# Delta-rule stage: gates of the first head pair by TensorE, another order of products, decays in the scan

### Which function is being tuned?

```python
g = jnp.cumsum(g.reshape(b, h, n, chunk), axis=-1)
decay = jnp.tril(jnp.exp(jnp.tril(g[..., :, None] - g[..., None, :])))
tri = jnp.tril(jnp.einsum('bhnck,bhndk->bhncd', k_beta, k) * decay, -1)
Tm = jsl.solve_triangular(eye + tri, jnp.broadcast_to(eye, tri.shape), lower=True)
v_new = Tm @ v_beta
k_cum = Tm @ (k_beta * jnp.exp(g)[..., None])
def step(S, inp):
    q_i, k_i, v_i, kc_i, g_i, dm_i = inp
    attn = jnp.where(keep_low, q_i @ jnp.swapaxes(k_i, -1, -2) * dm_i, 0.0)
    v_n = v_i - kc_i @ S
    out = q_i * jnp.exp(g_i)[..., None] @ S + attn @ v_n
    g_last = g_i[..., -1]
    S = S * jnp.exp(g_last)[..., None, None] + jnp.einsum('bhck,bhcv->bhkv', k_i * jnp.exp(g_last[..., None] - g_i)[..., None], v_n)
    return (S, out)
```

### Which lines change?

Five edits. (1) The gates of the first pair no longer come by a transfer: while the gate rows are at hand, sixteen matmuls of one identity column, broadcast over 64 columns, with the gate rows spread them in bank `B_[0]`, and VectorE does the mask and the shift that GpSimd did. (2) GpSimd clears `V2` in VectorE's place; for the first pair it does the key scales ahead of the exponents of the second pair and the gate weights. (3) TensorE multiplies values and keys with the inverse first, then makes the query products; VectorE's attention rows and query norms follow the new values. Two waits move with this to the next users of the bank. (4) The decays of pair `f` are made in step 4 of the round in which the keys of `f` are made, not at the end of the round before. (5) For the first pair they are made in step 0.

```diff
                     for i in range(HALF):
                         last = nc.tensor.transpose(bk[1][i][:, 0:GR], gs[:, i, :], ident[0:GR, 0:GR])
                     last.then_inc(gpe, 1)
+                    for e in E2:
+                        for t in range(TPS):
+                            row = t * H + e
+                            for c in range(CPT):
+                                last = nc.tensor.matmul(bk[0][1][c * CK:(c + 1) * CK, (e * TPS + t) * CK:(e * TPS + t + 1) * CK],
+                                                        ident[0:GR, row:row + 1].broadcast_to([GR, CK]), gs[:, 0, c * CK:(c + 1) * CK],
+                                                        start=True, stop=True)
+                    last.then_inc(gsel_mm, 1)
                     pe.wait_ge(gact, 3)
...
                 sp.wait_ge(gates_out, 2 * 16)
-                gates_in(0)
...
-                exponents(0)
+                for e in E2:
+                    last = nc.gpsimd.memset(V2[e][:, :, :, :], 0.0)
+                last.then_inc(v2_zero, 1)
                 for q in range(-1, PAIRS):
                     f = q + 1
                     if has(f):
                         prepare(f)
+                    if f == 0:
+                        key_scales(0)
                     if has(f + 1):
                         exponents(f + 1)
                     if has(f):
                         gate_weights(f)
-                        key_scales(f)
+                        if f > 0:
+                            key_scales(f)
...
                     if n == 0:
                         keys_first(f, 0)
                         keys_first(f, 1)
+                        if f == 0:
+                            decays(0, 0)
+                            decays(0, 1)
...
                     if n == 4:
-                        if f == 0:
-                            decays(0, 0)
-                            decays(0, 1)
                         keys_to_state(f, 1)
+                        if f > 0:
+                            decays(f, 0)
+                            decays(f, 1)
+                            nc.scalar.activation(warm[:, :], mhalf[:, 0:1], ACT.Silu)
...
-                    if has(f + 1):
-                        decays(f + 1, 0)
-                        decays(f + 1, 1)
-                        nc.scalar.activation(warm[:, :], mhalf[:, 0:1], ACT.Silu)
...
                 for e in E2:
-                    for c in range(CPT):
-                        nc.vector.memset(V2[e][rows(1 - c), :, c, :], 0.0)
+                    dve.wait_ge(gsel_mm, 1)
+                    nc.vector.tensor_tensor(gb[e][0][:, :, :], chunks(B_[0], e), wide(maskc), ALU.add).then_inc(gbl_done[e], 1)
+                for e in E2:
+                    dve.wait_ge(gbl_done[e], 1)
+                    nc.vector.tensor_tensor(gb[e][0][:, :, :], gb[e][0][:, :, :], spread(G_, 0, e)[:, :, 0:CK], ALU.add).then_inc(gbm_done[e], 1)
...
-                    if has(f):
-                        for e in E2:
-                            attention_rows(f, e)
-                            query_norms(f, e)
...
                     if has(f):
                         new_values(f, 0)
                         new_values(f, 1)
+                        for e in E2:
+                            attention_rows(f, e)
+                            query_norms(f, e)
...
                     i = t // 2
                     ge(pe, kc_done[i], f)
+                    ge(pe, at_done[i], f)
+                    ge(pe, ssq_done[i], f)
...
                     if has(f):
-                        query_gram(f, 0)
-                        query_gram(f, 1)
                         for e in E2:
                             pe.wait_ge(u_done[e], widened(f))
                             pe.wait_ge(vv_done[e], f + 1)
...
                         for e in E2:
-                            pe.wait_ge(at_done[e], f + 1)
-                            pe.wait_ge(ssq_done[e], f + 1)
                             for t in range(TPS):
                                 last = nc.tensor.matmul(A_[e][:, t * P:(t + 1) * P], KE[e][:, t, :], Uw[e][:, t, :], start=True, stop=True)
                             last.then_inc(kc_mm[e], 1)
+                        query_gram(f, 0)
+                        query_gram(f, 1)
```

More of the change, by code:

```diff
@@ L1078, in delta_rule @@
         Wq4 = W_qkvz.rearrange("(c p) n -> p c n", p=P)
-        gchain, gact, gpe, gdve, gates_out, egl_in = (sem(n) for n in ("gate_dve", "gate_act", "gate_pe", "gate_rows",
-                                                                       "gates_out", "egl_in"))
+        gchain, gact, gpe, gdve, gates_out, egl_in, gsel_mm, v2_zero = (sem(n) for n in (
+            "gate_dve", "gate_act", "gate_pe", "gate_rows", "gates_out", "egl_in", "gsel_mm", "v2_zero"))
         HIDDEN = ffn[0].shape[0]
@@ L1435, in exponents @@
                     for e in E2:
-                        pool.wait_ge(gb_in[e][f % 2], CPT * 16 * (f // 2 + 1))
+                        pool.wait_ge(gb_in[e][f % 2], CPT * 16 * ((f + 1) // 2))
                         nc.gpsimd.tensor_tensor(gb[e][f % 2][:, :, :], gb[e][f % 2][:, :, :], wide(maskc), ALU.add).then_inc(gbl_done[e], 1)
@@ L1723, in _ @@
                             act.wait_ge(vnc_done[e], f + 1)
+                            if f == 0:
+                                act.wait_ge(v2_zero, 1)
                             nc.scalar.copy(V2[e][rows(0), 0, 0, :], VV[e][rows(0), 0, :]).then_inc(kc_done[e], 1)
@@ L1942, in _ @@
                                     dve.wait_ge(vnc_done[e], q + 1)
+                                    dve.wait_ge(v2_zero, 1)
                                 nc.vector.scalar_tensor_tensor(V2[e][rows(c), t % 2, c, :], A_[e][rows(c), 0:DK], cneg[q % 2][rows(c), e, t:t + 1],
@@ L2127, in weights_across @@
                     ge(pe, tw_out, i - 1)
+                    if i < 2:
+                        pe.wait_ge(at_done[i], PAIRS)
+                        pe.wait_ge(ssq_done[i], PAIRS)
                     for j, (src, _) in enumerate(tern_cuts[4 * i:4 * i + 4]):
```

### What does the profiler show before the change?

The page is one execution under the profiler, slowest core; times in us unless marked ns, Lnnn a source line. Parts: engine busy times, 40 slices in busy tenths (PEclk is TensorE's granted clock), DMA queues, the critical chain, the costliest instruction groups (busy, mean ns, idle before and its releaser), DMA issues. The chain is left out here.

```text
span 494.5 us, 10634 instructions; the slowest of 8 cores (488.8 to 494.5 us)
## 1 busy us (share of the span) xinstructions
PE 408.1 (83%) x4128; PEld 325.9 (66%) x4128; DVE 332.8 (67%) x811; ACT 216.7 (44%) x509; POOL 132.0 (27%) x213
## 2 busy tenths in 40 slices
PE   3689999974989668439899899989998999974890
PEld 1347777753656457328899789868887898952460
DVE  7467877865798627416577897899679974453443
ACT  2444655632324135413255557554665444431341
POOL 4501231241000231270224455445434101011001
PEclk9699999998699866966659999999999999995895
DMA  7500000001600000162000020002000000000001
GB/s 203 163 1 1 2 0 1 2 0 35 147 0 0 0 2 2 44 178 72 17 4 21 1 88 14 12 2 89 4 1 2 3 3 1 1 1 0 0 2 42
DMA packets 18113, 14.38 MB, mean 29 GB/s; under 512 B 10336, under 2 KB 16272, under 8 KB 18064
## 3 DMA queue, kind: packets, MB, share of 16 engines
q1 hardware_dynamic: 18064, 13.71, 9.9%
HBM read 13.17 MB, written 0.54 MB: 28 GB/s over the span
## 5 line engine op out<-in xcount | busy, mean ns | idle before, releaser
L1734 DVE SCALAR_TENSOR_TENSOR gd_YK<-gd_bk,dc_cw,gd_YK 128x511 f32<-128x511 f32 (+2 forms) x48 | 35.2, 742 | 1.9 <-ACT gd_YK L1563 1.2
L329 ACT ACTIVATE at_PT<-at_psT 128x512 f32<-128x512 f32 x40 | 24.0, 599 | 21.4 <-PE at_psT L536 20.9
L451 DVE TENSOR_REDUCE at_nm<-at_psN 128x1 fp32r<-128x512 f32 (+2 forms) x48 | 23.0, 508 | 13.7 <-PE at_psN L520 13.2
L1675 ACT COPY gd_ZS<-gd_bk 128x128 f32<-128x128 f32 x40 | 10.7, 267 | 37.9 <-PE gd_bk L2252 37.9
L1076 POOL TENSOR_TENSOR dc_wlo<-dc_wh,dc_whi 128x512 fp32r<-128x512 f32 x14 | 18.0, 1306 | 34.4 <-ACT dc_whi L1073 32.9
L2281 PE MATMUL gd_bk<-gd_U,gd_ZS 64*64 64x32 f32 x640 | 24.8, 230 | 2.0 <-issue 2.0
L2021 PE MATMUL gd_bk<-gd_xhi,dc_whi 128*128 128x512 f32 x40 | 19.5, 486 | 7.4 <-ACT gd_KK L1597 7.4
L519 PE MATMUL at_psN<-at_KZ,at_QT 128*128 128x128 f32 (+2 forms) x64 | 22.0, 402 | 4.2 <-DVE at_nm L451 2.5
L2252 PE MATMUL gd_bk<-gd_L,gd_NTb 64*64 64x32 f32 x640 | 25.2, 233 | 0.0
L1658 ACT COPY gd_O<-gd_bk 64x128 f32<-64x128 f32 x56 | 13.5, 259 | 26.8 <-PE gd_bk L2210 26.7
L2252 PEld LDWEIGHTS gd_bk<-gd_L,gd_NTb 64*64 64x64 f32 x640 | 23.3, 151 | 2.0 <-issue 1.8
(11 more groups left out here) (409 smaller groups left out, 1183.1 us busy)
## 6 DMA issues: line engine op xcount, KB each, us to landing
dc_wh<-in_L_attn_W_qkvz SPq DMA_DIRECT2D x4, 1024.0 KB, 5.6
dc_wout<-in_L_attn_W_out SPq DMA_DIRECT2D x1, 1024.0 KB, 10.2
gd_gb<-gates SPq DMA_DIRECT2D x16, 64.0 KB, 7.2
prep<-in_L_ffn_w_fc SPq DMA_DIRECT2D x1, 1024.0 KB, 10.6
prep<-in_L_ffn_w_proj SPq DMA_DIRECT2D x1, 1024.0 KB, 10.9
prep<-in_L_ffn_w_down SPq DMA_DIRECT2D x1, 704.0 KB, 9.1
prep<-in_L_ffn_w_gate SPq DMA_DIRECT2D x1, 640.0 KB, 7.2
prep<-in_L_ffn_w_up SPq DMA_DIRECT2D x1, 640.0 KB, 6.9
```

What stands on the lines that cost most here:

```text
L329: nc.scalar.activation(PT[s % RPT][:, i, :], psT[n % RT][:, :], ACT.Exp).then_inc(exp_done, 1)
L451: done = nc.vector.tensor_reduce(out[:, k, col:col + 1], ps[:, c:c + (k + 1) * P], AX.X, ALU.max)
L1734: nc.vector.scalar_tensor_tensor(out[:, s:W], bank_[:, 0:W - s], cw[:, j, head(f, e), CONVK - 1 - s:CONVK - s], out[:, s:W], ALU.mult, ALU ...
```

### What were the times without the change?

| | |
|---|---|
| time, median of 3 runs | 498.95 us |
| the profiled execution: its time, its span on the slowest core (core 5) | 496.3 us, 494.5 us |
| spans of the eight cores | 488.8 to 494.5 us |
| busy: PE, DVE, ACT, POOL | 408.1, 332.8, 216.7, 132.0 us |
| delta-rule stage, about | 181 to 410 us |

### What happened to the run time?

Change in run time: +2.4%.

The changed kernel takes 511.43 us (median of 4 runs, 507.48 to 513.15) beside 498.75 us of the kernel before (median of 4): a ratio of 1.0243, 95% interval 1.0178 to 1.0307. It is slower by some 12 us, where 6.5 us less were forecast. The profiled execution took 511.21 us; its slowest core, core 3, has a span of 509.1 us, the fastest of the eight 497.4 us, and the mean granted clocks are 0.863 to 0.889 where before they were 0.886 to 0.904.

A forecast was written before the change was run, and what follows sets the result against it. The prediction took TensorE's idle time before the first pair's triangle product as the limit to remove. 14 us gained against 8 lost took 6 to 6.5 off 499: 492.5 us, 486.5 to 498 in 8 cases of 10.

The forecast's parts named there:

- the term of 1.5 us for each of three scans: Step 4 of three scans: exponentials and table loads ahead of the output copy lose 1.5 us each, after later waits.
- The gain at the start: First head pair of the delta-rule stage: first triangle product at about 210.5 instead of 221.42, gaining 11 us.
- the gain by the clock: Around 222 to 250 us, TensorE at 0.62 clock: less idle time in front brings the clock back earlier, 3 us gained.
- The order of products: Value and key products directly behind the inverse wait for widening copies: 2 us after the first pair, 0.6 us three times.
- The wait for the widening copies behind the first pair: After the first pair, with no heads to transpose, value and key products wait for ScalarE's four copies: 2 us lost.
- the 0.6 us at each of the other three boundaries: After the other three pairs, value and key products wait for the widening copies: 0.6 us lost each.
- The way to the other side that was named: No clock gain, each scan loses 3.3 us or more, each boundary 2 us: near 501 us; slower given 0.07.

The follow-up runs named there:

- only the first pair's part: Kernel before with first-pair gates spread by TensorE, exponents by VectorE, key scales first, first decays in step 0; product order and later decays unchanged: 497.25 us, ratio 0.9961.

### Why was the prediction wrong?

Forecast: 492.5 us, from 14 us gained (11 at the start, 3 by the clock) and 8 lost (3.8 by the order of products, 4.5 by the decays in the scan). These terms make 5.7 us and so 493.3. Measured: 511.4 us.

Medians over the eight cores of each profiled execution show where the time went. A round goes from the end of one pair's key product to that of the next; "first round" starts at the first triangle product, "rest" is all behind the fourth round.

| us | first triangle product at | first round | second to fourth | rest |
|---|---|---|---|---|
| kernel before | 221.7 | 37.4 | 148.0 | 85.0 |
| changed kernel | 209.8 | 37.5 | 167.2 | 89.4 |
| only the decays moved | 221.4 | 38.1 | 158.7 | 88.2 |
| only the first pair's part | 208.9 | 37.0 | 156.6 | 88.2 |
| only the sixteen matmuls, no reader | 220.4 | 38.2 | 156.7 | 88.0 |
| only the order of products | 220.8 | 36.6 | 147.8 | 89.7 |
| first pair's part, no weight loads | 210.1 | 35.5 | 147.1 | 84.3 |

**The main cause of the outcome is the move of the decays into step 4 of the scan.** Put back into the changed kernel's old place they bring its ratio to the kernel before from 1.0243 to 1.0025 (0.9989 to 1.0061), 499.8 us; moved alone, in the kernel before, they cost 2.26% (1.40 to 3.12%), 11 us. The step that failed is the term of 1.5 us for each of three scans. It took the table load, two exponentials and the load back, 3.3 us, off against a wait that was there and against later waits. The first part holds: TensorE's wait before the state product grew from 1.08 us to 3.19 us, so 2.1 us. But later waits took up next to nothing: on the two cores that kept the full clock in the third round's scan, it took 2.0 to 2.1 us longer with the decays moved alone. And there was a second part that the sum had no term for. The wait lies in a stretch where TensorE is otherwise nearly always busy, and on six of eight cores it took the clock from full (2.4 GHz) to half (1.2 GHz) for 3.4 to 6.8 us; there a matmul of 512 columns took 0.63 us in place of 0.40, and the scan was 3.4 to 4.5 us longer, not 1.5. The three rounds together lost 10.7 us by it (158.7 beside 148.0). The table loads themselves were sized rightly: 1.28 us each. The Trainium skill (ScalarE: Activation LUTs, section "What ACT_TABLE_LOAD costs") gives 1283 ns for the load, as the trace has it, and a drain of about 1380 ns beside it; here the exponentials begin 0.01 us behind the load and nothing of a drain is seen.

**The gain at the start was right and did not stay.** The first triangle product was forecast at 210.5 us and came at 210.49 on the slowest core, at 207.5 to 210.6 on the eight. Yet the first pair's part alone brings 0.39% (from 0.90% faster to 0.12% slower), 2 us. This is the second step that failed: the gain by the clock, "3 us of a possible 10 or more", has the wrong sign. In the first round the clock hardly moved, 0.62 before and 0.64 after on the slowest core; one core of eight had 0.89 there and took 31.1 us, as two had 0.90 and 30.5 us before, with waits as long as the others', and what decides it is not shown. And in the third round, whose work the first pair's part doesn't touch, the clock fell to half for 17.0 to 20.5 us on all cores: with that part alone the levels of the round took 39.0 us where they had taken 29.4.

The cause of that fall is a halt of TensorE in the middle of 32 equal matmuls, 1.0 to 2.3 us long, which no semaphore ends. Three things show what it is. With nothing but the sixteen small matmuls added to the kernel before, and none of the earlier start, it turns up at the same matmul and the levels take 37.1 us. With the weight loads left out it is gone, the round takes 49.7 us at full clock, and the kernel 483.5 us beside a kernel before at 501.8. And counted in TensorE's list of matmuls and operand loads (the load of a matmul's fixed operand), the halts of all kernels stand at whole multiples of 256 from one another, give or take one, and each ends 1.1 to 1.7 us after a 16 KB block of instructions has landed. The DMA queues' view of the changed kernel shows the load with 96.3% of the DMA engines' time just before the halt and such a block at its end.

So TensorE's instructions arrive late when their fetch falls into the 1 MB load. Sixteen matmuls more move the end of a block to an earlier place of the program: in the third round it is reached 5.4 to 5.5 us behind the issue of the load, on every core, where it was 7.2 to 7.3 us. The kernel before had such halts too, on four cores in the first round (0.7 to 2.3 us) and on three in the third (0.4 to 1.0 us); in the third the clock fell behind one of them, for 6.9 us. The Trainium skill (Runtime: NRT & Kernel Launch, section "Instruction fetch mechanics") says that instructions come by the engine's own DMA queue in blocks of 256 while the current ones run, and that this is mostly hidden. The first half fits these traces; against the second stand the 1.0 to 2.9 us.

**The order of products came near its size by luck**: 3.8 us forecast, 0.49% (0.15 to 0.84%) or 2.4 us measured with it alone. The wait for the widening copies behind the first pair was 1.6 us where 2 were put down. But the 0.6 us at each of the other three boundaries did not appear: the second to fourth round took 147.8 us beside 148.0. What was lost lies behind the fourth round, 89.7 us beside 85.0. Every kernel with one part of the change and the weight loads has 3 to 5 us there; the changed kernel's clock stood at half for 28.7 us of that stretch where it had stood for 24.0, and no run was aimed at the cause, which stays open.

Together: first pair's part -2, order +2.4, decays +11.3 make 11.7 us; the whole change measured 12. In the second to fourth round the decays' 10.7 us and the 8.6 us of the halts make up the 19.2 that the changed kernel lost.

**The way to the other side that was named** had two of the right elements, no gain by the clock and more than 2 us in each scan, and ended at 501 us, 10 us short. Its own terms, three scans at 3.3 us and three or four boundaries at 2 us against 11 us gained, make 504 to 506; and it knew of no halt in the third round.

### What carries over to other kernels?

Before work is moved on an engine, ask what stands behind it in that engine's list and who waits for that: the table loads stood at the end of a round, and moved ahead of a copy on which a chain of VectorE and TensorE turned they cost 11 us. Where TensorE is nearly always busy at full clock, a new wait costs its length and can cost the half clock behind it, so its price is read from the windows around a similar wait, on all cores, and not from its length. And look at the rounds that a diff doesn't touch: compare the granted clock round by round, and where a run of equal matmuls breaks with "issue", count the list up to it, look for a large load in flight, and try the same list with a few instructions more, before the gain is put down to the change. Moving or splitting the load was not tried here.

### What did the runs show of the hardware?

A large load on the data queue can stop an engine in mid-run. In the four kernels that have the sixteen matmuls and the weight loads TensorE stood for 1.0 to 2.9 us in the middle of a run of equal matmuls, 5.4 to 5.5 us behind the issue of the third round's 1 MB load, on every core, and not at all without the loads. The place goes by the list and not by the time: the halt comes after the 18th of 32 matmuls in two kernels whose third rounds lie 16 us apart, and all 60 halts of over 0.3 us that no semaphore ends in the delta-rule stage of the eight traces lie whole multiples of 256 matmuls and operand loads apart, give or take one.

The clock did not come back alike, and the length of the idle time alone does not tell what it will do. Behind waits of 3.0 to 3.4 us in the scans it stood at half for 3.4 or 6.8 us or did not fall at all. Behind the halts of 1.0 to 2.9 us in the third round it stood at half for 17.0 to 20.5 us, although TensorE was busy in all of it on the changed kernel's slowest core (17.10 of 17.10 us); behind halts of 1.2 to 1.4 us in the second round of three kernels it was 6.8 to 10.2 us. A halt of 0.97 us brought it down, one of 0.96 us did not.
